# Attention and experts on eight cores: projection groups split in four and spread over the head steps

### What does this kernel compute?

```python
qkv = x @ w_qkv                      # x (2, 8192, 1024), 16 heads of 64
# windows of 128 queries; keys and values of the window before, its own and the next (384)
scores = einsum('bhnqe,bhnke->bhnqk', q * scale, k_ctx)
scores = where(valid, scores, NEG)
out = einsum('bhnqk,bhnke->bhnqe', softmax(scores), v_ctx)
x = layernorm(x + out)
gate_probs = softmax(x @ Wg + bg)    # 8 experts, the best two, weights normalised
y = sum_e weight_e * (gelu(x @ W1[e] + b1[e]) @ W2[e] + b2[e])
x = layernorm(x + y)
```

### What does the change do?

The groups of a chunk are k, k, q, q, v, v, and x; a projection group is cut in four parts, and the 24 parts of a chunk follow its 16 head steps, two behind an even step and one behind an odd one. The x group follows step 15 of the next chunk. ScalarE evacuates a group one step after the step in which its last part stands. The gates are no longer a group: they write a spare piece of the transposes' bank at step 6, and VectorE copies them ahead of the transposes of that pair. VectorE's copy of the x transposes moves from head step 14 to head step 1 of the chunk after. The places of residual, statistics and normalisation stay.

```diff
 PRO = [("k", c, i) for c in range(3) for i in range(2)] + [("q", 0, 0), ("q", 0, 1)] + \
       [("v", c, i) for c in range(3) for i in range(2)]
 NPRO_KQ = 8
-
-
-def pair_groups(i):
-
-    w, p = i // 8, i % 8
-    if p < 6:
-        if w > NCH - 2:
-            return None
-        return (("k", w + 3, p), ("q", w + 1, p - 2), ("v", w + 3, p - 4))[p // 2]
-    return (("x", "g")[p - 6], w - 1, 0) if w >= 1 else None
-
-
 NPAIR = NCH * H // 2
 GROUPS = list(PRO)
-GROUP_AT = {}
-for _i in range(NPAIR + 8):
-    _g = pair_groups(_i)
-    if _g is not None:
-        GROUP_AT[_i] = len(GROUPS)
-        GROUPS.append(_g)
+
+PARTS, GATES = {}, {}
+DONE_AT = {}
+for _w in range(NCH + 1):
+    if _w <= NCH - 2:
+        _new = [("k", _w + 3, 0), ("k", _w + 3, 1), ("q", _w + 1, 0), ("q", _w + 1, 1), ("v", _w + 3, 0), ("v", _w + 3, 1)]
+        for _u in range(24):
+            _j = H * _w + 2 * _u // 3
+            PARTS.setdefault(_j, []).append((len(GROUPS) + _u // 4, _u % 4))
+            if _u % 4 == 3:
+                DONE_AT[len(GROUPS) + _u // 4] = _j
+        GROUPS += _new
+    if _w >= 1:
+        _j = H * _w + (15 if _w < NCH else 12)
+        PARTS.setdefault(_j, []).append((len(GROUPS), 0))
+        GROUPS.append(("x", _w - 1, 0))
+        GATES[H * (_w + 1) + 6 if _w < NCH else H * _w + 14] = _w - 1
 GNO = {g: n for n, g in enumerate(GROUPS)}
 
 EV_ACT, EV_DVE = {}, {}
 for _n, _g in enumerate(GROUPS):
-    if _g[0] in "xg":
+    if _g[0] == "x":
         EV_DVE[_n] = len(EV_DVE) + 1
     else:
         EV_ACT[_n] = len(EV_ACT) + 1
+EVAC_AT = {}
+for _n, _j in DONE_AT.items():
+    EVAC_AT.setdefault(_j + 1, []).append(_n)
 LAST_QKV = GNO[("v", XCH - 1, 1)]
 
 LAST_OF_X = {c: max(n for n, g in enumerate(GROUPS)
...
+    gt_bank = ps_pt[:, 768:768 + 2 * NEXP].bitcast(F32)
...
 
 
     def pe(t):
-        def group(n):
+        def part(n, u):
             kind, c, half = GROUPS[n]
             bank = ps_qk[n % 2]
-            if n >= 2:
-                if n - 2 in EV_ACT:
-                    t.wait_ge(s_ga, EV_ACT[n - 2])
-                else:
-                    t.wait_ge(s_gd, EV_DVE[n - 2])
-            if kind in "kqv":
+            if u == 0:
+                if n >= 2:
+                    if n - 2 in EV_ACT:
+                        t.wait_ge(s_ga, EV_ACT[n - 2])
+                    else:
+                        t.wait_ge(s_gx, EV_DVE[n - 2])
+                if kind in "kqv":
+                    xc = c + 1 if kind == "q" else c
+                    t.wait_ge(s_xin[xc % RX], 16 * (xc // RX + 1))
+                    t.wait_ge(s_w[kind][half], 16)
+            if kind in "kq":
                 xc = c + 1 if kind == "q" else c
-                t.wait_ge(s_xin[xc % RX], 16 * (xc // RX + 1))
-                t.wait_ge(s_w[kind][half], 16)
-            if kind in "kq":
-                w0 = {"q": 0, "k": D}[kind] + 512 * half
-                for sub in range(4):
-                    for dc in range(8):
-                        mm = t.matmul(bank[:, 128 * sub:128 * (sub + 1)],
-                                      wqkv_b[:, dc, w0 + 128 * sub:w0 + 128 * (sub + 1)], xT_S[:, xc % RX, dc, :],
-                                      start=(sub == 0 and dc == 0), stop=(sub == 3 and dc == 7))
+                w0 = {"q": 0, "k": D}[kind] + 512 * half + 128 * u
+                for dc in range(8):
+                    mm = t.matmul(bank[:, 128 * u:128 * (u + 1)], wqkv_b[:, dc, w0:w0 + 128], xT_S[:, xc % RX, dc, :],
+                                  start=(u == 0 and dc == 0), stop=(u == 3 and dc == 7))
             elif kind == "v":
                 w0 = 2 * D + 512 * half
-                for dc in range(8):
-                    mm = t.matmul(bank[:], xT_S[:, xc % RX, dc, :], wqkv_b[:, dc, w0:w0 + 512],
+                for dc in range(2 * u, 2 * u + 2):
+                    mm = t.matmul(bank[:], xT_S[:, c % RX, dc, :], wqkv_b[:, dc, w0:w0 + 512],
                                   start=(dc == 0), stop=(dc == 7))
-            elif kind == "x":
+            else:
                 t.wait_ge(s_x1, c + 1)
                 for dc in range(8):
                     mm = t.transpose(bank[:].bitcast(BF16)[:, 128 * dc:128 * (dc + 1)],
                                      x1r[:, c, 128 * dc:128 * (dc + 1)], I_b[:])
-            else:
-                t.wait_ge(s_gd, EV_DVE[GNO[("x", c, 0)]])
-                t.matmul(bank[:, 0:NEXP], ones_f[:], bg_s[:], start=True, stop=False)
-                for dc in range(8):
-                    mm = t.matmul(bank[:, 0:NEXP], x1T[:, dc, :], wg_b[:, dc, :], start=False, stop=(dc == 7))
-            mm.then_inc(s_grp, 1)
+            if kind == "x" or u == 3:
+                mm.then_inc(s_grp, 1)
+
+        def group(n):
+            for u in range(4):
+                part(n, u)
+
+        def gates(w):
+
+            t.wait_ge(s_gx, w + 1)
+            if w >= 1:
+                t.wait_ge(s_gl, w)
+            t.matmul(gt_bank, ones_f[:], bg_s[:], start=True, stop=False)
+            for dc in range(8):
+                mm = t.matmul(gt_bank, x1T[:, dc, :], wg_b[:, dc, :], start=False, stop=(dc == 7))
+            mm.then_inc(s_gt, 1)
 
         def scores(j):
             w, h = j // H, j % H
...
                     mm = t.transpose(ps_pt[:, 384 * (j % 2) + 128 * c:384 * (j % 2) + 128 * (c + 1)],
                                      probs_u[:, j % 4, 128 * c:128 * (c + 1)], I_b[:])
                 mm.then_inc(s_ptr, 1)
+                if j in GATES:
+                    gates(GATES[j])
             if j % 2:
                 if 1 <= i <= NPAIR:
                     av(i - 1)
-                if i in GROUP_AT:
-                    group(GROUP_AT[i])
+            for n, u in PARTS.get(j, ()):
+                part(n, u)
+            if j in GATES and i >= NPAIR:
+                t.wait_ge(s_ptc, NPAIR)
+                gates(GATES[j])
 
 
         t.wait_ge(c_tri, 16)
         t.wait_ge(s_msum, 1)
-        t.wait_ge(s_gd, len(EV_DVE))
+        t.wait_ge(s_gx, NCH)
+        t.wait_ge(s_gl, NCH)
         t.matmul(ps_y[:, 0, 0:128], tri[:, 0:128], Mb[:], start=True, stop=True)
         t.matmul(ps_y[:, 0, 512:640], tri[:, 128:256], Mb[:], start=True, stop=True).then_inc(s_rk, 1)
         t.wait_ge(s_tab, 2)
...
 
         def copy_pair(i):
             v.wait_ge(s_ptr, 2 * i + 2)
+            if 2 * i in GATES:
+                gate_l(GATES[2 * i])
             if i >= 2:
                 v.wait_ge(s_av, i - 1)
             v.tensor_copy(out=probsT[:, i % 2, :], in_=ps_pt[:, 0:768]).then_inc(s_ptc, 1)
...
             n = GNO[("x", w, 0)]
             v.wait_ge(s_grp, n + 1)
             if w >= 1:
-                v.wait_ge(s_grp, GNO[("g", w - 1, 0)] + 1)
-            v.tensor_copy(out=x1T[:], in_=ps_qk[n % 2][:].bitcast(BF16)).then_inc(s_gd, 1)
+                v.wait_ge(s_gt, w)
+            v.tensor_copy(out=x1T[:], in_=ps_qk[n % 2][:].bitcast(BF16)).then_inc(s_gx, 1)
 
         def gate_l(w):
-            n = GNO[("g", w, 0)]
-            v.wait_ge(s_grp, n + 1)
-            v.tensor_copy(out=Lall[:, w, :], in_=ps_qk[n % 2][:, 0:NEXP]).then_inc(s_gd, 1)
+            v.wait_ge(s_gt, w + 1)
+            v.tensor_copy(out=Lall[:, w, :], in_=gt_bank).then_inc(s_gl, 1)
 
         for j in range(3):
             negmax(j)
-        for j in range(H * (NCH + 1) + 1):
+        for j in range(H * (NCH + 1)):
             if j + 3 < 2 * NPAIR:
                 negmax(j + 3)
             if j % 2 and j < 2 * NPAIR:
...
                 normalize(w - 1)
             if h == 10 and w >= 1:
                 apply(w - 1)
-            if h == 14 and w >= 1:
-                gate_x(w - 1)
-            if h == 0 and w >= 2:
-                gate_l(w - 2)
+            if h == 1 and w >= 2:
+                gate_x(w - 2)
+            if h == 7 and w == NCH:
+                gate_l(NCH - 2)
+        gate_x(NCH - 1)
+        gate_l(NCH - 1)
 
 
         gm = tb[:, 0, 0:NCH]
-        v.wait_ge(s_gd, len(EV_DVE))
+        v.wait_ge(s_gl, NCH)
         v.wait_ge(s_av, NPAIR)
         v.wait_ge(s_grp, len(GROUPS))
         v.tensor_reduce(out=gm, in_=Lall[:], axis=AX.X, op=ALU.max)
...
                     s.wait_ge(s_rcp, 2 * (w - 2) + h // 8 + 1)
                 s.activation(out=probs_u[:, j % 4, :], in_=ps_sc[j % 3][:, 0:384], func=AF.Exp, bias=stc(C_NM + j % 4),
                              scale=1.0, accum_out=stc(C_L + 16 * (w % 2) + h)).then_inc(s_exp, 1)
-            if j % 2 and j >= 3 and GROUP_AT.get(j // 2 - 1) in EV_ACT:
-                evac(GROUP_AT[j // 2 - 1])
+            for n in EVAC_AT.get(j, ()):
+                evac(n)
             if h == 6 and w >= 1:
                 s.wait_ge(s_stt, w)
                 if w >= 2:
```

More of the change, by code:

```diff
@@ L128, in build_nc @@
     s_w = {k: [sem(f"s_w{k}{i}") for i in range(2)] for k in "kqv"}
-    s_grp, s_ga, s_gd = sem("s_grp"), sem("s_ga"), sem("s_gd")
+    s_grp, s_ga, s_gx, s_gt, s_gl = (sem(n) for n in ("s_grp", "s_ga", "s_gx", "s_gt", "s_gl"))
```

(2 more changed lines are left out.)

### What did one profiled run look like?

The page is one execution under the profiler, slowest core; times in us unless marked ns, Lnnn a source line. Parts: engine busy times, 40 slices in busy tenths (PEclk is TensorE's granted clock), DMA queues, the critical chain, the costliest instruction groups (busy, mean ns, idle before and its releaser), DMA issues.

```text
span 1878.1 us, 44036 instructions; the slowest of 8 cores (1799.9 to 1878.1 us)
## 1 busy us (share of the span) xinstructions
PE 1576.2 (84%) x17514; PEld 1110.8 (59%) x17514; DVE 430.0 (23%) x877; ACT 620.1 (33%) x1996; POOL 477.0 (25%) x496
## 2 busy tenths in 40 slices
PE   3899999996049988998998998899898899999932
PEld 3466666663037766776676775676575676677600
DVE  0366766666300000000000000000000000000067
ACT  1456555663013322232232332232232232233222
POOL 2000000000733332332233232232233233332152
PEclk9899999995569998999999999999999999999955
DMA  9589762109910299179639879629959909920096
GB/s 159 77 200 271 237 212 73 30 25 153 232 38 25 57 173 181 44 141 177 124 69 181 188 128 174 140 42 177 192 95 182 179 30 161 222 53 24 35 301 236
DMA packets 83048, 255.28 MB, mean 136 GB/s; under 512 B 43498, under 2 KB 50522, under 8 KB 70562
## 3 DMA queue, kind: packets, MB, share of 16 engines
q0 software_dynamic: 67872, 181.55, 53.3%
q1 hardware_dynamic: 14978, 70.92, 10.8%
HBM read 1400.62 MB, written 70.78 MB: 783 GB/s over the span
## 4 chain that ended last, share of the span: by engine, by line
PE 59%; DMA 20%; issue 8%; DVE 6%; POOL 3%; ACT 2%; DVEq 1%; another core or an unknown queue 0%; ACTq 0%; POOLq 0%; SPq 0%
PE ps_h L386 23%; PE ps_y L397 21%; DMA Wsl<-we,widx 17%; PE ps_qk L267 6%; PE ps_sc L297 3%; PE ps_pt L339 2%; DMA wqkv_b<-wqkv 2%; POOL xs L884 2%; DVE stats L436 1%; DVE probsT L442 1%; DVE t1b L701 1%; PE ps_qk L273 1%; DVEq L716 1%; ACT probs_u L766 1%; PE ps_h L375 1%
## 5 line engine op out<-in xcount | busy, mean ns | idle before, releaser
L386 PE MATMUL ps_h<-xT,Wsl 128*128 128x128 bf16 x9984 | 629.7, 222 | 100.3 <-DMA Wsl<-we,widx 60.5
L386 PEld LDWEIGHTS ps_h<-xT,Wsl 128*128 128x128 bf16 x9984 | 594.9, 99 | 179.4 <-issue 123.5
L793 ACT ACTIVATE hs<-ps_h,b1g 128x128 bf16<-128x128 f32 x1248 | 356.9, 368 | 868.7 <-PE ps_h L386 838.3
L397 PE MATMUL ps_y<-Wsl,hs 128*128 128x512 bf16 x2496 | 597.2, 382 | 1.4 <-issue 1.4
L890 POOL DMA_INDIRECT Wsl<-we,widx x312 | 308.5, 989 | 842.7 <-PE ps_y L397 751.1
L397 PEld LDWEIGHTS ps_y<-Wsl,hs 128*128 128x128 bf16 x2496 | 233.4, 99 | 227.4 <-issue 11.1
L684 DVE COPY xT<-ps_h 128x1024 bf16<-128x1024 bf16 x39 | 27.0, 691 | 903.8 <-PE ps_h L375 862.4
L436 DVE TENSOR_REDUCE stats<-ps_sc 128x1 f32<-128x384 f32 x256 | 141.1, 555 | 179.2 <-PE ps_sc L301 76.2
L267 PE MATMUL ps_qk<-xT_S,wqkv_b 128*128 128x128 bf16 x2176 | 135.4, 222 | 28.1 <-DMA mask_b<-maskr 27.9
L766 ACT ACTIVATE probs_u<-ps_sc,stats 128x384 bf16<-128x384 f32 x256 | 147.4, 583 | 27.9 <-DVE stats L436 21.9
L267 PEld LDWEIGHTS ps_qk<-xT_S,wqkv_b 128*128 128x128 bf16 x2176 | 126.2, 100 | 28.2 <-issue 28.2
(11 more groups left out here) (138 smaller groups left out, 668.5 us busy)
## 6 DMA issues: line engine op xcount, KB each, us to landing
xs<-x1r SPq DMA_DIRECT2D x32, 1024.0 KB, 16.0
ys<-yo SPq DMA_DIRECT2D x39, 512.0 KB
Wsl<-we POOLq DMA_DIRECT2D x8, 2048.0 KB
xch<-xh SPq DMA_DIRECT2D x16, 512.0 KB, 4.9
out<-outb SPq DMA_DIRECT2D x16, 512.0 KB
wqkv_b<-wqkv POOLq DMA_DIRECT2D x6, 1024.0 KB, 30.5
Wsl<-we,widx POOLq DMA_INDIRECT x312
xT_S<-xt POOLq DMA_DIRECT2D x18, 256.0 KB, 11.0
```

The costliest lines, as they stand in the source:

```text
L386: mm = t.matmul(ps_h[TURN_U[n] % 2][:, c, :], Wsl[:, wsl(k), FS * dc + 128 * c:FS * dc + 128 * (c + 1)], xT[:, b % RXT, dc, :], start=(dc ...
L397: mm = t.matmul(ps_y[:, b % 3, 512 * dh:512 * (dh + 1)], hs[:, n % 3, c, :], Wsl[:, wsl(k), 8 * FS + D * c + 512 * dh:8 * FS + D * c + 512 ...
L793: a = s.activation(out=hs[:, n % 3, c, :], in_=ps_h[TURN_U[n] % 2][:, c, :], func=AF.Gelu, bias=b1g[:, b % RB1, 4 * k + c:4 * k + c + 1])
```

### What were the times without the change?

| | |
|---|---|
| Time, median of 3 runs | 1875.38 us (1873.77 to 1878.43) |
| Profiled execution: its time; span of its slowest core | 1879.82 us; 1878.1 us |
| Spans of the 8 cores | 1799.9 to 1878.1 us |
| TensorE busy (matmul) | 1576.2 us, 84% |
| VectorE, ScalarE, GpSimd busy | 23%, 33%, 25% |
| Projections k and q (L267), v (L273) | 135.4 and 70.3 us |
| Scores (L297), transposes of probabilities (L339) | 86.2 and 88.6 us |
| Attention with projections | about 100 to 423 us of the span |

### What was expected?

TensorE was taken to bound the chunks with projections; +0.6 to +1.8 us a chunk made 8 to 25 us over 14 chunks, plus 0 to 4 us for later expert weights: 1892 us, range 1876 to 1910.

### Did it help?

Run time went up by 2.6%.

| | before | after |
|---|---|---|
| Median, lowest and highest of four runs, us | 1874.58 (1866.12 to 1878.43) | 1936.94 (1916.57 to 1951.45) |
| Ratio, 95% interval | | 1.0265 (1.02 to 1.033) |
| Profiled execution: time; span of the slowest core, us | 1879.82; 1878.1 | 1916.57; 1914.9 |
| First token transpose of the experts, median of 8 cores, us of the span | 524.1 | 575.8 |

The kernel became 2.65% slower, about 50 us. (Some executions of either kernel are held back for a while and run longer; ratios and the table of experiments leave those out, which leaves 1916.57 and 1929.83 us of the changed kernel.) The last row of the table is read from the first start of that transpose on each core: 51.7 us later, so about the whole loss has happened before the experts begin. In the page of after TensorE is busy 1596.1 us (83% of the span), VectorE 22%, ScalarE 32%, GpSimd 25%.

A forecast was written before the change was run, and what follows sets the result against it.

The forecast's parts named there:

- the main stall: Ahead of head step 10's scores, with one quarter left at step 9: a stall near 2.2 us, 1.3 more than before.
- the ring: Step 10's exponential on ScalarE stands behind VectorE's variance at step 9, so it comes 3.35 us after step 9 starts.
- the sum: Per chunk: 2.2 + 0 to 1.2 + 0.2 us against 1.8 us of stalls before, so +0.6 to +1.8 us.
- The clock: TensorE over chunks with projections: read as busy 87.00 of 94 us at full clock; no term for a lower clock.
- The small waits: TensorE's stalls in a chunk other than step 10's: 0.2 us kept after the change.
- The one at step 7: Stall of 0.56 us at head step 7, waiting for ScalarE's exponentials; even spacing was expected to cut it.
- The cutting: On TensorE: the change takes no work off, only splits groups and moves them; no term of its own.
- The evacuations: Right behind a group's end, one step ahead of the exponential TensorE needs, four of six before short steps: 0 to 1.2 us a chunk.
- The later start of the expert weights: The last value group ends about four steps later, and with it starts expert weight loading: 0 to 4 us.
- The way to the other side: VectorE and ScalarE run ahead, step 10's stall stays near 0.84 us, others go: 0.9 us a chunk back, 1863 us; faster 0.13.

### Why was the prediction wrong?

**The direction and the main stall were right.** The forecast was slower, 1892 us (1876 to 1910); the changed kernel took 1916.57 and 1929.83 us, 2.65% more than before. The reason given was that ScalarE's exponential of head step 10 is tied to the start of step 9, 3.35 us later, and that the change leaves a quarter of a group there to cover this time instead of a whole one. It gave a stall near 2.2 us; it is 2.06 us against 0.84 before, and the tie itself did not move (3.29 us). The loss is read best from the start of the experts' first token transpose, which the change made 51.7 us later (524.1 to 575.8 us of the span). Moving ScalarE's logarithm and exponential of the deviation from step 9 to step 11, with nothing of the split changed, took the stall away and brought that start back to 541.8 us, 34.0 of the 51.7 us. The same move in the kernel before gave 6.7 us, so between 27 and 34 us, half to two thirds of the loss, hang on that one ring of VectorE, ScalarE and TensorE. Undoing the spacing alone, with the gates in their new place, gave a ratio of 1.0019 (0.998 to 1.0059) to the kernel before. So the main cause is shown: spreading the projections evenly took the cover away from waits that were not even, the 3.3 us of the ring above all.

**The step that failed is the sum: it forecast 0.6 to 1.8 us a chunk, and 51.7 / 14 = 3.7 us are measured.** The stall itself was right, 1.2 us more. Three other terms stood at nothing or had the wrong sign.

*The clock.* The prediction read TensorE's clock as full before and took it for granted after. Over 130 to 420 us it was granted 0.94 to 0.96 on the eight cores, and all 57 slow stretches there begin at or close to the end of a 2.06 us stall. A chunk without slow rows takes 26.7 us and the mean chunk 27.8 us, so the clock took about 1.1 us a chunk, as much again as the stall's growth. With the stall away the clock was 1.00; with a whole group put back behind step 9 (a stall of 0.72 us, 1894.37 us) it was 0.99 to 1.00.

*The small waits.* Of the stalls other than the one at step 10 the sum kept 0.2 us. The one at step 7 did go, as forecast. But the waits for VectorE's copy of the transposes rose from 3.2 to 13.6 us between 130 and 440 us, some 0.25 us a chunk before (13 chunks) and 1.2 us after (11.2 chunks). Where all groups stood whole behind odd steps these waits were few, and with three quarters behind every odd step they were back at 3.7 us: a whole group had hidden that copy, a quarter does not. This is a second case of the argument made for step 10, and it was missed. It is also one reason why putting one whole group back behind step 9, which brought stall and clock to where they had been, left the first transpose 32.8 us late: the waits for the copy were still 17.5 us there.

*The cutting.* The prediction said that the change takes no work off TensorE; it adds some. With the logarithm and the evacuations moved, at a clock of 1.00, a matmul took 81.1 ns of busy time on average against 79.2 before, some 0.5 us a chunk, and 79.2 again when the quarters stood together. With the stall's growth the three terms give 1.2 + 1.1 + 1.0 + 0.5 = 3.8 us a chunk, against the 3.7 measured.

**The evacuations were a term of 0 to 1.2 us a chunk, and it is near the lower end.** Two small waits for exponentials behind an evacuation did come, 0.3 us each at steps 6 and 14. Evacuating five of six groups two steps later instead of one took them away, and the ratio to the kernel before stayed, 1.0296 (1.0196 to 1.0396): the waits for the copy grew by what they had been. Once the logarithm was moved, moving the evacuations too left the first transpose where it was, 540.0 against 541.8 us.

**The later start of the expert weights**, a term of 0 to 4 us, cannot be told apart: it is inside the 51.7 us, and no run moved it alone.

**The way to the other side did not occur.** It was that VectorE and ScalarE, no longer burdened by bunched steps, run ahead and the stall at step 10 stays near 0.84 us. None of the engines in the ring could run ahead of TensorE's step 9.

What stays open: the split between these terms is read from traces of one execution each, and no run undid the waits for the copy alone. They came back whenever another wait was taken away (16.4 us with the logarithm moved, 19.9 with the evacuations later, 27.9 with both, against 13.6).

### What carries over to other kernels?

Even spacing of filler work is right only where the waits are even. Before splitting it, look for the step at which an in-order engine waits for a value that is itself released by this step; measure from the step's start to the release, and leave at least that much work there, or move the small operation to where its input is old. Ask the same of every wait that the bunched work covered, the small ones too: here the copy of each pair of transposes was one. And when TensorE, at full clock before, is given a longer stall, put the clock into the sum, from rows at either level.

### What was not expected of the hardware?

The clock fell without a long stall too. In the kernel before with the logarithm moved, TensorE's waits from 130 to 440 us were the fewest of all (6.6 us for exponentials, none over 0.6 us), yet the granted clock of 130 to 420 us was 0.96 to 0.98 on the eight cores, against 1.00 with the stalls of 0.84 us in place. And with the quarters behind odd steps, where the longest stall was 1.2 us, it went lower (down to 0.90) than with the 2.06 us stalls. So the length of the longest wait does not by itself tell whether the clock falls.

The trace does show where it fell in the kernel before with the move: 37 of the 38 slow stretches on the eight cores begin 0.6 to 1.3 us behind the gates' matmuls, at the end of some 4 us in which the x group and the gates stand in place of projections. Timeline of TensorE there:

```profile
256.18 0.61 PE L278 MATMUL ps_qk<-I_b,x1r 128*128 128x128 bf16 x8
...
258.82 0.35 PE L284 MATMUL ps_qk<-wg_b,x1T 128*128 128x8 bf16 x8
...
260.34 3.58 PE L267 MATMUL ps_qk<-xT_S,wqkv_b 128*128 128x128 bf16 x32
```

The group at 260.34 us takes 3.58 us where such a group takes 1.95 at full clock. The kernel before has the same x group and gates, and its clock stayed at 1.00. Why the same stretch costs the clock only once the stall of 0.84 us is gone was not found out here.
